# The last node stage of a graph network moved into the third gather loop

### Which function is being tuned?

```python
def _gat_layer(x, W, al, ar, b, src, dst):
    z = (x @ W).reshape(n, HEADS, ODIM)
    e = leaky_relu(sum(z * al)[src] + sum(z * ar)[dst], 0.2)
    ex = exp(e - segment_max(e, dst)[dst])
    denom = segment_sum(ex, dst)
    out = segment_sum(z[src] * (ex / denom[dst])[:, :, None], dst)
    out = out + x.reshape(n, HEADS, ODIM)
    out = out + b.reshape(HEADS, ODIM)
    return elu(out).reshape(n, HID)
h = relu(layernorm(x)); x = x + _L0_gnn_ref(h, W_neigh, W_self, b_self, src, dst)
h = relu(layernorm(x)); x = x + gat_layer(gat_layer(h, W0, ...), W1, ...)
```

### What was edited?

The third loop gets the argument `final`. At the start of each of its chunks VectorE finishes the ELU of the two tiles of the chunk before (`elu_out`), then divides the two tiles that the table names and adds bias and residual (`attend`); ScalarE does Relu and Exp later in the chunk (`elu_exp`); SyncE loads the residual and `x1` rows and stores the output rows two chunks behind its other loads. The bias is now added by VectorE and not by GpSimd. A second table, `out_row`, names the output tile; spare entries go to tiles that are written again at the end. A block after the loop does the last three tiles in two passes, and the separate stage goes, with the resetting of the lanes and of `base_row` that followed the loop. The first loop puts the table back for the third.

```diff
+            def hin_load(sp, tiles):
+                for m in range(PAIRS):
+                    sp.dma_start(node_in[:, m, :], tile_rows(hin_tab, tiles[m])).then_inc(s["fin_hin"], 16)
+            def x1_for_out(sp, tiles):
+                for m in range(PAIRS):
+                    sp.dma_start(node_x[:, m, :], tile_rows(x1_tab, tiles[m])).then_inc(s["fin_xin"], 16)
+            def out_store(sp, n, tiles):
+                sp.wait_ge(s["fin_out"], n + 1)
+                for m in range(PAIRS):
+                    sp.dma_start(tile_rows(out, tiles[m]), node_e[:, m, :]).then_inc(s["fin_stored"], 16)
+            def attend(dve, n, tiles):
+                V = nc.vector
+                for m in range(PAIRS):
+                    sums = accf[:, bass.ds(tiles[m] * AW, AW)].rearrange("p (h d) -> p h d", h=HEADS)[:, :, HD]
+                    V.tensor_scalar(node_inv[:, m * HEADS:(m + 1) * HEADS], sums, 1e-30, None,
+                                    ALU.max).then_inc(s["fin_den"], 1)
+                dve.wait_ge(s["fin_den"], PAIRS * n + PAIRS)
+                V.reciprocal(node_inv[:, :], node_inv[:, :]).then_inc(s["fin_inv"], 1)
+                dve.wait_ge(s["fin_inv"], n + 1)
+                for m in range(PAIRS):
+                    v = accf[:, bass.ds(tiles[m] * AW, AW)].rearrange("p (h d) -> p h d", h=HEADS)
+                    V.tensor_tensor(node_a[:, m, :].rearrange("p (h d) -> p h d", h=HEADS), v[:, :, 0:HD],
+                                    node_inv[:, m * HEADS:(m + 1) * HEADS].unsqueeze(2)
+                                    .broadcast_to([P, HEADS, HD]), ALU.mult).then_inc(s["fin_div"], 1)
+                dve.wait_ge(s["fin_hin"], 16 * PAIRS * n + 16 * PAIRS)
+                V.tensor_tensor(node_in[:, :, :], node_in[:, :, :],
+                                bias[2][:, :].unsqueeze(1).broadcast_to([P, PAIRS, D]), ALU.add).then_inc(s["fin_res"], 1)
+                dve.wait_ge(s["fin_div"], PAIRS * n + PAIRS)
+                dve.wait_ge(s["fin_res"], n + 1)
+                V.tensor_tensor(node_a, node_a, node_in[:, :, :], ALU.add).then_inc(s["fin_a"], 1)
+            def elu_exp(act, n, first=False):
+                act.wait_ge(s["fin_a"], n + 1)
+                if not first:
+                    act.wait_ge(s["fin_stored"], 16 * PAIRS * n)
+                nc.scalar.activation(node_e[:, :, :], node_a, ACT.Relu, scale=-1.0).then_inc(s["fin_neg"], 1)
+                act.wait_ge(s["fin_neg"], n + 1)
+                nc.scalar.activation(node_e[:, :, :], node_e[:, :, :], ACT.Exp, scale=-1.0).then_inc(s["fin_exp"], 1)
+            def elu_out(dve, n):
+                V = nc.vector
+                dve.wait_ge(s["fin_exp"], n + 1)
+                V.scalar_tensor_tensor(out=node_e[:, :, :], in0=node_e[:, :, :], scalar=-1.0, in1=node_a,
+                                       op0=ALU.add, op1=ALU.max).then_inc(s["fin_elu"], 1)
+                dve.wait_ge(s["fin_elu"], n + 1)
+                dve.wait_ge(s["fin_xin"], 16 * PAIRS * n + 16 * PAIRS)
+                V.tensor_tensor(node_e[:, :, :], node_e[:, :, :], node_x, ALU.add).then_inc(s["fin_out"], 1)
...
+                        def final_moves(n, first=False, last=False):
+                            tiles = slot_tiles(sp, PAIRS * n, (1 if last else 2) * PAIRS)
+                            if not last:
+                                sp.wait_ge(s["fin_a"], n + 1)
+                                hin_load(sp, tiles[PAIRS:])
+                            if not first:
+                                out_store(sp, n - 1, slot_tiles(sp, PAIRS * n - PAIRS, PAIRS, out_row, DONE))
+                            x1_for_out(sp, tiles[0:PAIRS])
...
                             for c in range(UNROLL):
                                 load(g, c, False)
...
+                                if final:
+                                    final_moves(sp.snap(g.n + (c - 2)))
...
                             if gat and left >= 1:
                                 weigh(g.n + c + 1)
+                            if final:
+                                elu_exp(act, g.n + c, nth == 0)
...
+                            if final:
+                                if not start:
+                                    elu_out(dve, g.n + (c - 1))
+                                attend(dve, n, slot_tiles(dve, PAIRS * n, PAIRS))
                             if more:
                                 pack_el(g1, c1)
                             add(g, c, 0, base[0], first)
...
-        aggregate("gat1", z_tab, True)
-        node_stage("last", False, 1, True)
+        aggregate("gat1", z_tab, True, final=True)
```

More of the change, by code:

```diff
@@ L136, in gnn_kernel @@
         slot_row = sb("slot_row", [1, PAIRS * (NCH + 1)], I32)
+        out_row = sb("out_row", [1, PAIRS * (NCH + 1)], I32)
+        first_row = sb("first_row", [1, PAIRS * NCH])
         last_row = sb("last_row", [1, PAIRS * NCH])
-        left = sb("left", [1, 2])
+        left = sb("left", [1, 3])
         base_row = sb("base_row", [1, (NCH + 1) * QUADS], I32)
@@ L195, in gnn_kernel @@
         node_z = sb("node_z", [P, PAIRS, ROW])
+        node_x = node_lhs[:, :].rearrange("p (a d) -> p a d", a=PAIRS)
+        node_a = node_z[:, :, 0:D]
+        node_e = wz[0][:, :, 0:D]
+        node_inv = sb("node_inv", [P, PAIRS * HEADS])
         node_deg = sb("node_deg", [P, PAIRS])
@@ L561, in _ @@
                     then(V.tensor_copy(slot_row[:, m:PAIRS * NCH:PAIRS], ready))
+                    then(V.tensor_copy(first_row[:, m:PAIRS * NCH:PAIRS], ready))
+                    then(V.tensor_scalar(ready, ready, float(DONE - 1 + m), None, ALU.min))
+                    then(V.tensor_copy(out_row[:, m:PAIRS * NCH:PAIRS], ready))
+                then(V.tensor_copy(left[:, 2:3], left[:, 0:1]))
         def half_load(sp, tab, buf, g, half, done, rows_limit):
@@ L677, in gnn_kernel, with aggregate @@
         sage_rounds = nc.values_load(rounds_i[0:1, 1:2], min_val=1, max_val=NT + 1)
-        def aggregate(name, table, gat):
+        def aggregate(name, table, gat, final=False):
             width = ROW if gat else D
@@ L695, in aggregate @@
                 sm("tables", SLOTS)
+                for n, shares in (("fin_hin", "node_xin"), ("fin_xin", "node_xout"), ("fin_den", "node_deg"),
+                                  ("fin_inv", "node_inv"), ("fin_div", "node_mean"), ("fin_res", "node_zero"),
+                                  ("fin_a", "node_x1"), ("fin_neg", "node_std"), ("fin_exp", "node_relu"),
+                                  ("fin_elu", "node_stats"), ("fin_out", "node_agg"), ("fin_stored", "node_hout")):
+                    s[n] = stage_sem(f"agg_{shares}")
                 for n in ("el_cols", "el_rows", "fwd_local", "bwd_local", "tile_last", "tile_first", "tile_ends",
@@ L741, in tile_rows, with slot_tiles @@
                 return tab[bass.ds(tile * P, P), :]
-            def slot_tiles(eng, at_, count):
+            def slot_tiles(eng, at_, count, of=slot_row, top=NT + PAIRS - 1):
                 return nc.values_load_multi_w_load_instructions(
-                    slot_row[0:1, bass.ds(at_, count)], [eng.engine], min_val=0, max_val=NT + PAIRS - 1,
+                    of[0:1, bass.ds(at_, count)], [eng.engine], min_val=0, max_val=top,
                     skip_runtime_bounds_check_because="written as a tile number, at most a spare one")[1]
@@ L886, in z_tails @@
                                   ps_z[m][:, D + HEADS:D + 2 * HEADS]).then_inc(s["node_tail"], 1)
-            with nc.Fori(0, rounds if gat else sage_rounds) as rnd:
+            def hin_load(sp, tiles):
[4 more added lines that the diff above has]
+                    sp.dma_start(node_x[:, m, :], tile_rows(x1_tab, tiles[m])).then_inc(s["fin_xin"], 16)
@@ L889, in aggregate @@
+            with nc.Fori(0, sage_rounds if final or not gat else rounds) as rnd:
                 with nc.Block() as block:
@@ L950, in _ @@
                             x1_load(sp, slot_tiles(sp, 0, PAIRS))
+                        if final:
+                            hin_load(sp, slot_tiles(sp, 0, PAIRS))
                         for c in range(UNROLL):
@@ L954, in _ @@
                                 node_moves(c - SLOTS, first=(c == SLOTS))
+                            if final and c >= 2:
+                                final_moves(c - 2, first=(c == 2))
                         with loop(sp, 1, ITER) as i:
@@ L964, in _ @@
                                 node_moves(ITER * UNROLL + c - SLOTS)
+                            if final:
+                                final_moves(ITER * UNROLL + c - 2)
+                        if final:
+                            final_moves(NCH - 2)
+                            final_moves(NCH - 1, last=True)
+                            out_store(sp, NCH - 1, slot_tiles(sp, PAIRS * NCH - PAIRS, PAIRS, out_row, DONE))
+                            sp.wait_ge(s["fin_stored"], 16 * PAIRS * NCH)
                         if not gat:
@@ L1519, in _ @@
```

(39 more changed lines are left out.)

### What does the profiler show before the change?

The page is one execution under the profiler, slowest core; times in us unless marked ns, Lnnn a source line. Parts: engine busy times, 40 slices in busy tenths (PEclk is TensorE's granted clock), DMA queues, the critical chain, the costliest instruction groups (busy, mean ns, idle before and its releaser), DMA issues. The chain is left out here.

```text
span 6796.7 us, 109120 instructions
## 1 busy us (share of the span) xinstructions
PE 5006.4 (74%) x24393; PEld 3820.7 (56%) x24393; DVE 3893.4 (57%) x11944; ACT 3479.8 (51%) x9244; POOL 4661.8 (69%) x4763
## 2 busy tenths in 40 slices
PE   1277777777777688888888888668888888888850
PEld 0266666656666466666666666446666666666630
DVE  3344444444444366666666666766666666666667
ACT  0555555555555355555555555335555555555534
POOL 1377777777777477777777777227777777777753
PEclk9988888888888699999999999778999999999975
DMA  5665656556565344444444444344444444444435
GB/s 88 188 180 176 180 176 179 177 178 178 177 180 176 93 111 111 110 111 109 110 110 110 110 110 110 115 138 111 111 111 111 111 110 110 111 110 111 110 102 184
DMA packets 580517, 899.47 MB, mean 132 GB/s; under 512 B 169525, under 2 KB 429621, under 8 KB 580151
## 3 DMA queue, kind: packets, MB, share of 16 engines
q0 software_dynamic: 225792, 629.71, 33.8%
q1 hardware_dynamic: 354553, 268.09, 13.0%
HBM read 748.30 MB, written 149.08 MB: 132 GB/s over the span
## 5 line engine op out<-in xcount | busy, mean ns | idle before, releaser
L992 POOL DMA_INDIRECT slots<-z_tab,rec x3136 | 2989.6, 953 | 963.3 <-issue 947.8
L1150 PE MATMUL pair<-slots,onehot 128*128 128x260 f32 (+1 forms) x9408 | 2754.4, 438 | 690.6 <-DMA slots<-h_tab,rec 640.3
L1150 PEld LDWEIGHTS pair<-slots,onehot 128*128 128x128 f32 x9408 | 1906.6, 214 | 1109.8 <-issue 816.5
L1025 ACT ACTIVATE onehot<-lanes,rec 128x128 f32<-128x128 f32 x4704 | 1499.0, 389 | 1870.3 <-PE pair L1150 1857.3
L992 POOL DMA_INDIRECT slots<-h_tab,rec x1568 | 1489.8, 950 | 481.6 <-issue 470.5
L1323 DVE SCALAR_TENSOR_TENSOR acc<-pair,rec,acc 128x260 f32 (+1 forms) x2352 | 1032.5, 479 | 722.8 <-PE pair L1150 677.6
L1435 DVE TENSOR_TENSOR slots<-slots,ps_w 128x1040 f32<-128x1040 f32 x784 | 941.7, 1222 | 153.4 <-PE ps_w L1223 148.2
L1028 ACT ACTIVATE onehot<-onehot,one_c 128x512 f32<-128x512 f32 x1176 | 848.8, 722 | 38.1
L1196 PE MATMUL ps_x<-w_self_neigh,er_x 128*64 128x128 f32 x6272 | 841.1, 284 | 11.0 <-ACT w_self_neigh L1037 11.0
L1196 PEld LDWEIGHTS ps_x<-w_self_neigh,er_x 128*64 128x64 f32 x6272 | 695.7, 141 | 122.7 <-issue 73.1
L1366 DVE COPY soft<-slots 128x64 f32<-128x64 f32 x196 | 42.6, 218 | 926.6 <-DMA slots<-z_tab,rec 926.6
(11 more groups left out here) (217 smaller groups left out, 4938.1 us busy)
## 6 DMA issues: line engine op xcount, KB each, us to landing
slots<-z_tab,rec POOLq DMA_INDIRECT x3136
z_tab<-node_z SPq DMA_DIRECT2D x198, 132.0 KB
node_in<-x_tab SPq DMA_DIRECT2D x198, 128.0 KB
x_tab<-node_in SPq DMA_DIRECT2D x198, 128.0 KB
hin_tab<-er_x SPq DMA_DIRECT2D x198, 128.0 KB
slots<-h_tab,rec POOLq DMA_INDIRECT x1568
slots<-hin_tab SPq DMA_DIRECT2D x28, 896.0 KB, 5.1
z_tab<-slots SPq DMA_DIRECT2D x14, 924.0 KB, 4.2
```

Of the source, the lines that this page charges most:

```text
L992: pool.indirect_dma_start(slots[:, k, t, 0:width], None, table, bass.IndirectOffsetOnAxis(ap=rec[:, c, t:t + 1], axis=0),).then_inc(s["row ...
L1025: nc.scalar.activation(onehot[:, b, t, :], lanes[:, :], ACT.Abs, bias=rec_f[:, c, col:col + 1]).then_inc(s["wz0"], 1)
L1150: last = T.matmul(banks[(QUADS * c + q) % BANKS][:, 0:cols_in], onehot[:, b, t, :], slots[:, k, q * QT + t, 0:cols_in], start=(t == 0), st ...
```

### What were the times without the change?

| | |
|---|---|
| time, median of 3 | 6789.67 us (6789.2 to 6791.03) |
| the profiled execution's own time | 6798.54 us |
| its span | 6796.7 us |
| busy share PE, DVE, ACT, POOL | 74%, 57%, 51%, 69% |
| 98 chunks with 16 gathers in each loop | 1568 from `h_tab`, 3136 from `z_tab` |
| traffic in the first loop (1900 to 2000 us) | 178 GB/s, DMA share 0.60 |
| traffic in the third loop (4700 to 5700 us) | 111 GB/s, DMA share 0.41 |
| DVE and ACT busy in 4700 to 5700 us | 657.74 and 544.09 us |

### What was predicted before the run?

The prediction took GpSimd's gather issue to pace the third loop, with VectorE slightly overrunning it, and the last stage to lie on the path to the end: 6789.67 - 190 + 78 = about 6678 us, between 6600 and 6760.

### Did it help?

| | before | after |
|---|---|---|
| median | 6790.35 us | 6686.03 us (6678.25 to 6689.84) |
| profiled span | 6796.7 us | 6682.6 us |

What follows compares the result with a forecast made beforehand.

Steps and rivals of the forecast that it cites:

- the old stage lay wholly on the path to the end: End of kernel: the last stage and its set-up, 227.5 us, go; about 38 us replace them, 190 us saved.
- GpSimd paces the third loop: Third loop: 16 gathers a chunk make about 20.1 us; VectorE waits 4.8 us a chunk where the new work goes.
- The prices of VectorE's operations: Third loop, per chunk: four 128x512 operations 2.8 us, two divisions 1.0, three tiny ones 0.5, waits and loads about 1; sum 5.3.
- the microsecond for waits and register loads: Third loop, VectorE: about 1 us a chunk, estimated, for waits between dependent operations and for loading tile numbers.
- VectorE would overrun the gathers by about 1 us a chunk and lose 78 us: Third loop: 5.3 us of new work against 4.8 us idle; 0.8 us a chunk taken, 98 times, 78 us lost.
- The way to the other side: Third loop: VectorE overruns by 2.1 us a chunk, TensorE and ScalarE wait; 206 us lost, about 6806 us; slower 0.08.
- the added transfers would not slow the gathers: Third loop: the added transfers bring traffic near that of the first loop, which kept its pace; no loss was priced.

### Why was the prediction right in its time and wrong about the loop?

The kernel became 104 us faster, 6790.35 to 6686.03 us, and the main cause is the last node stage that is gone from behind the third loop. In the two traces the stretch from the last gather to the end fell from 251.9 to 63.2 us, 188.7 us won. Two runs without node work in the loop show it too: with the old stage behind the loop the kernel took 6793.9 us, with the two new passes instead 6626.5 us. Against the gain stand 52.0 us lost in the third loop and 22.6 us lost before it. The prediction had 6678 us: 190 won, 78 lost. Its time was 8 us off, but the loss was the sum of two others than the one it named. That these two came to 74.6 us, near its 78, was luck.

- **That the old stage lay wholly on the path to the end** and would give back 190 us: right. From the last accumulation to the end it took 227.5 us before and 33.1 after, 194.4 us won; 38 us had been allowed for what replaces the stage.
- **That GpSimd paces the third loop** at 16 gathers a chunk and VectorE's idle time lies just where the work is put: right. After the change GpSimd still waits only 5.8 us in 1600 for others.
- **The prices of VectorE's operations**: right singly (0.69 us for 128x512; the divisions took 0.43 and not 0.49 us), too high in the sum: from the first new operation to the copy of the next chunk's columns one chunk without a wait took 5525.17 - 5520.85 = 4.3 us, not 5.3. The operations alone make 4.2 us of that, so the microsecond for waits and register loads was the term that was too large.
- **That VectorE would overrun the gathers by about 1 us a chunk and lose 78 us**: this step failed. After the change VectorE still waited 0.8 us a chunk for gathered rows, so it had not overrun them. The loop lost 52 us because GpSimd's gathers became longer: those that started beside one of the four operations with both 128x512 operands in SBUF took up to 0.51 us more, those beside operations with an operand in PSUM, or beside none, nothing more. The prediction took the price of 0.69 us from an addition of the first loop whose second operand lies in PSUM; the duration carried over, but the new operations with both operands in SBUF also held the gathers. With the second operand taken from PSUM, the same durations, transfers and waits left in place, the loop fell from 2023.1 to 1972.7 us, VectorE waited 0.4 us a chunk, and the kernel took 6638.4 us. With the transfers taken out instead, the gathers still took 983 ns and the kernel 6672.3 us. The rest of the work was nearly free: with none of it in the loop, the loop took 1967.3 us and the kernel 6626.5 us.
- **The way to the other side, that VectorE's operations stretch beside the gathers and VectorE becomes the pacemaker (6806 us)**: it did not come. The operations took 683 to 693 ns on average beside the gathers; it was the gathers that stretched.
- **That the added transfers would not slow the gathers**: right in the main. With them, gathers beside no operation and beside operations with an operand in PSUM were as short as before (-0.001 us); without them, the mean gather was still 983 ns against 989. A cost of some microseconds beside that is not excluded: without them the kernel took 6672.3 us.
- **Not foreseen**: the gathers of the first two loops, which the change does not touch, became longer; their shortest took 949 and 952 ns and not 942. This cost 28 us as a mean over all profiles; in the first pair of traces the two loops lost 24.3 us, and 22.6 us with what lies around them. The kernel with the new tables but the old last stage took 6793.9 us and doesn't show it; with the new end and every old tensor in its old place it took 6684.4 us and does. So it is neither the place of tensors nor the set-up, but something that comes with the new end of the program; its cause is open.

The hold is what the Trainium skill says in "SBUF — State Buffer", section "Who interferes with whom": a VectorE instruction with two SBUF inputs contends with a GpSimd instruction that reads SBUF, and one with at most one SBUF input outside the two-port modes does not. The trace agrees on both (0.15 to 0.43 us more on average beside the four new operations of the first kind, -0.001 us beside the second). The same section has it, as inferred, that such an addition spares the generation of descriptors, which needs only writes; here the gathers that GpSimd issued with an index list in SBUF were held, so for them the measurement decides.

### What carries over to other kernels?

Where GpSimd's gathers pace a loop, a VectorE operation put into idle time is not free because VectorE has the time: ask whether both its long operands lie in SBUF, and price each gather that starts beside it at up to the rest of that operation. Reading the second operand from PSUM, in an operation of the same size, cost the gathers nothing here. The sign was in the trace of the kernel before: its gathers had a median of 949 ns and a maximum of 1205, and between 4600 and 6400 us all 51 that took over 0.03 us more had started beside an operation with both operands in SBUF, 37 of them beside one softmax operation. So look at what runs beside the longest of a group, not only at its mean. And compare the loops that a change doesn't touch as a control: here they held about a third of the loss, and two terms that nobody had named made one right sum.

### What did the runs show of the hardware that was not expected?

- A gather that started 0.09 us into a two-operand SBUF addition of 0.69 us took 1.42 instead of 0.95 us, while the addition kept its 0.69 us. In this trace the 157 held gathers beside the four new operations were held for what was left of the operation less 0.12 to 0.14 us.
- The minimum duration of a gather was 942 or 943 ns in all loops in the three profiles with the old last stage, and 949, 952 and 942 ns in the three loops in all five profiles without it, with nothing changed in the first two loops.
- ScalarE's two new activations (0.61 and 0.63 us) and the added traffic (150 instead of 111 GB/s) cost the loop little: with them and with PSUM operands it took 1972.7 us, without any node work 1967.3 us.
